# Routing of an expert layer: quarter rows sorted and merged, keys by one-hot products, last gathers between the turns

**Trace summary.** One profiled execution on the slowest core, in us unless ns is written; L12 is line 12 of the kernel. 1 busy time (PEld: TensorE's weight loads), 2 busy tenths in 40 slices (PEclk: granted clock), 3 DMA queues, 4 the chain that ended last, 5 costly groups with the idle time before them and its releaser, 6 DMA issues. The chain is left out here.

```text
span 2106.8 us, 45772 instructions
## 1 busy us (share of the span) xinstructions
PE 1393.7 (66%) x17482; PEld 996.8 (47%) x17482; DVE 1504.7 (71%) x3073; ACT 1022.1 (49%) x1945; POOL 540.9 (26%) x438
## 2 busy tenths in 40 slices
PE   3777888883266068999999999999887200462600
PEld 2444555552266057666777666766665200241400
DVE  2788888883599425677777777877775699994046
ACT  0566666672122012567777777877785000342500
POOL 0244444444000000011211111111221000563756
PEclk8899898996578556989999999999996555676855
DMA  7244444436976636655555665563421060231355
GB/s 123 77 151 151 151 151 150 148 124 130 202 165 157 182 60 154 148 135 149 146 145 144 151 145 150 147 154 93 109 66 53 15 199 0 68 90 48 101 152 186
DMA packets 469430, 267.08 MB, mean 127 GB/s; under 512 B 248096, under 2 KB 452000, under 8 KB 468704
## 3 DMA queue, kind: packets, MB, share of 16 engines
q1 hardware_dynamic: 433248, 226.88, 40.8%
q0 software_dynamic: 8416, 21.28, 3.5%
q10 hardware_dynamic: 27552, 16.00, 3.3%
HBM read 151.34 MB, written 112.72 MB: 125 GB/s over the span
## 5 line engine op out<-in xcount | busy, mean ns | idle before, releaser
L1058 POOL TENSOR_TENSOR pr<-br,wk 128x1024 f32<-128x1024 f32 x64 | 135.8, 2121 | 764.2 <-DVE two L1309 598.8
L448 DVE SCALAR_TENSOR_TENSOR acc<-proj,cw,acc 128x512 f32<-128x512 f32 x288 | 271.1, 942 | 59.9 <-ACT acc L412 51.9
L515 PE MATMUL pP<-hT,wqkv 128*128 128x512 f32 x384 | 215.8, 691 | 66.0 <-ACT acc L412 51.5
L1758 ACT ACTIVATE hgT<-pT,scT 128x128 f32<-128x128 f32 x128 | 51.6, 453 | 263.0 <-PE pT L1740 262.9
L802 PE MATMUL pf<-vwin,band 128*96 128x88 f32 x512 | 79.3, 333 | 94.3 <-DMA band<-taps_d 94.3
L515 PEld LDWEIGHTS pP<-hT,wqkv 128*128 128x128 f32 x384 | 73.7, 213 | 132.0 <-ACT acc L412 57.1
L1158 DVE SCALAR_TENSOR_TENSOR xx<-pU,nrk,kv 128x128 f32<-128x128 f32 x256 | 77.4, 344 | 79.8 <-PE pU L1366 75.0
L1475 PE MATMUL pM<-bT,w1b 128*128 128x512 f32 x256 | 132.1, 642 | 0.0
L802 PEld LDWEIGHTS pf<-vwin,band 128*96 128x96 f32 x512 | 78.4, 198 | 95.1 <-DMA vwin<-qkv_d 50.8
L1366 PEld LDWEIGHTS pU<-state,kq 64*64 64x64 f32 x2048 | 85.8, 149 | 51.9 <-issue 47.7
L1093 ACT ACTIVATE bT<-pX 128x512 f32<-128x512 f32 x128 | 76.4, 597 | 67.8 <-PE pX L1433 67.6
(11 more groups left out here) (226 smaller groups left out, 3789.5 us busy)
## 6 DMA issues: line engine op xcount, KB each, us to landing
qkv_d<-tm SPq DMA_DIRECT2D x48, 512.0 KB, 3.0
qk_d<-sil SPq DMA_DIRECT2D x32, 512.0 KB, 3.9
kv<-qkv_d SPq DMA_DIRECT2D x128, 128.0 KB, 3.3
br<-qkv_d SPq DMA_DIRECT2D x128, 128.0 KB, 3.0
xw<-in_x SPq DMA_DIRECT2D x16, 512.0 KB, 4.8
hT_d<-hT SPq DMA_DIRECT2D x16, 512.0 KB, 3.7
band<-taps_d SPq DMA_DIRECT2D x128, 64.0 KB, 2.1
qT<-qk_d SPq DMA_DIRECT2D x64, 128.0 KB, 3.2
```

The lines of the kernel that those rows point to most:

```text
L448: dve.scalar_tensor_tensor(acc[:, m % 2, :], proj[:, m, at:at + WIN], cw[:, m, tap:tap + 1], acc[:, m % 2, :], ALU.mult, ALU.add).then_inc ...
L515: i = pe.matmul(pP[:, m % 2, :], wqkv[:, k, m // 2, (m % 2) * P:(m % 2 + 1) * P], hT[:, t % 2, k, :], start=(k == 0), stop=(k == KT - 1))
L1058: pool.tensor_tensor(pr[:, :, :, :, :].rearrange("p k h n d -> p (k h n) d"), groups(t), wk[:, t // GT % 2, t % GT, :, :, :].rearrange("p ...
```

**Starting point.**

| what | value |
|---|---|
| median of 3 runs | 2104.33 us (2098.6 to 2108.16) |
| profiled execution: time, span | 2108.59 us, 2106.8 us |
| Sinkhorn ends, first MAX8 of the routing | 1685.14 us, 1685.79 us |
| last gather of tokens issued | 2001.76 us |
| load of the keys issued, keys in use | 2008.18 us, 2014.68 us |
| first of the 64 last gathers | 2017.06 us |
| TensorE busy, granted clock, 1684 to 1800 us | 0.42 us, 0.50 |
| TensorE busy, granted clock, 1920 to 2005 us | 51.94 us, 0.79 |
| VectorE, GpSimd busy, 2018 to 2107 us | 58.22 us, 61.51 us |

**Computes.**

```python
g = jnp.swapaxes(sinkhorn(gate_logits), -1, -2)    # 4 batches x 8 experts = 32 rows of 2048
gv, idx = jax.lax.top_k(g, m)                      # m = 256; equal values: lower index first
hard_gates = (gate_values > 0.5).astype(x.dtype)
routed = xh[bi, hi, routed_indices]
out = jnp.einsum('bhmei,ehio->bhmeo', routed, experts4) * hard_gates[..., None]
y = jnp.zeros_like(xh).at[bi, hi, routed_indices].set(out)   # a token's last expert wins
x = x + gb * y
```

**Change tried.** The 32 rows are cut into quarters of 512 values that lie on all 128 partitions, and each quarter's 256 largest are sorted. Two merges join them, 64 partitions first and then 32: each takes the better of a sorted list and a reversed one (`better_half`) and sorts the outcome in 8 stages (`sort_rest`); each stage also moves the places, with the lower place first among equal values. The key of each token is no longer scattered and reloaded but made by TensorE from one-hot factors (`keys_of`) and read from PSUM. The turns go batch by batch, `hg` has 8 buffers instead of 4, `routed_d` is one tensor for each batch, and the last gathers begin after 40 turns, one after each gather of tokens. The diff, cut to its core:

```diff
+            dve.tensor_copy(by_quarter[:, :, :, :].rearrange("p j s r -> p s j r"),
+                            g3.rearrange("p (s j) r -> p s j r", s=NSEG)).then_inc(s_q.sem, 1)
+            dve.wait_ge(s_t.sem, s_t.at(0))
+            dve.tensor_copy(K.G[:, :], pgt[:, :, :].rearrange("r t p -> r (t p)")).then_inc(s_e.sem, 1)
...
+            for j in range(SEG // P):
+                i = pe.transpose(pgt[:, j, :], by_quarter[:, j, :, :].rearrange("p s r -> p (s r)"), K.ident[:, :])
+            i.then_inc(s_t.sem, 1)
...
+    KEYS, FIRST, SHOW = 12, 40, 46
...
+        def of(t):
+            b, w, e = t // TPR, t % TPR // NE, t % NE
+            return w, b * NE + e, b
+        def by_expert(b):
+            return keys[:, b % 2, 0:NE * TPB].rearrange("p (e t) -> p e t", e=NE)
...
-            all_landed(sp, s_sc, NH * B)
-            sp.dma_start(keys[:, :, :], K.key_d.rearrange("(t p e) o -> p t (e o)", p=P, e=NE)).then_inc(s_kl.sem, 16)
...
+            def winners(t):
+                b = t // TPB
+                after(pool, s_n, b)
+                if t % TPB == 0:
+                    all_landed(pool, s_eo, (b + 1) * TPR)
                 after(pool, s_o, t, 8)
-                pool.indirect_dma_start(og[:, t % 8, :], None, K.routed_d,
+                pool.indirect_dma_start(og[:, t % 8, :], None, K.routed_d[b],
                                         bass.IndirectOffsetOnAxis(ap=rowu[:, t:t + 1], axis=0)).then_inc(s_og[t % 8].sem, 16)
+            pool.wait_ge(s_v.sem, s_v.at(0, B + 1))
+            for u in range(TILES + FIRST):
+                if (t := turn(u, 0, TURNS)) is not None:
+                    w, r, b = of(t)
+                    after(pool, s_tr, t, 8)
+                    pool.indirect_dma_start(hg[:, t % 8, :], None, K.h2_d,
+                                            bass.IndirectOffsetOnAxis(ap=toku[:, w, r:r + 1], axis=0)).then_inc(s_ga[t % 8].sem, 16)
+                if (t := turn(u, FIRST, TILES)) is not None:
+                    winners(t)
...
+            def sort_quarters():
+                for i in range(HT):
+                    eight = slice(i * 8, (i + 1) * 8)
+                    dve.max(top[:, eight], K.G[:, :]).then_inc(s_k.sem, 1)
                     dve.wait_ge(s_k.sem, s_k.at(i, 1))
-                    dve.max_index(K.i8[:, :], K.m8[:, :], K.G[:, :]).then_inc(s_k.sem, 1)
+                    dve.max_index(topi[:, eight], top[:, eight], K.G[:, :]).then_inc(s_k.sem, 1)
                     dve.wait_ge(s_k.sem, s_k.at(i, 2))
...
+                    dve.match_replace(K.G[:, :], top[:, eight], K.G[:, :], -1.0).then_inc(s_k.sem, 1)
+                    dve.wait_ge(s_k.sem, s_k.at(i, 3))
+                dve.wait_ge(s_kv.sem, s_kv.at(0))
+                dve.tensor_scalar(topf[:, :], topi[:, :], basef[:, 0:1], None, ALU.add).then_inc(s_f.sem, 1)
+            def better_half(n, here, there, values, places):
+                z = best[here, 0, :, :]
+                x, ix, o = values[here, :], places[here, :], other[here, :, :]
+                dve.tensor_copy(o[:, 0, :], values[there, ::-1]).then_inc(s_half.sem, 1)
+                dve.tensor_copy(o[:, 1, :], places[there, ::-1]).then_inc(s_half.sem, 1)
+                dve.wait_ge(s_half.sem, s_half.at(n, 2))
+                dve.tensor_tensor(gap[here, 0, :], o[:, 0, :], x, ALU.subtract).then_inc(s_half.sem, 1)
+                dve.tensor_tensor(gap[here, 1, :], ix, o[:, 1, :], ALU.subtract).then_inc(s_half.sem, 1)
+                dve.tensor_tensor(z[:, 0, :], x, o[:, 0, :], ALU.max).then_inc(s_half.sem, 1)
+                dve.wait_ge(s_half.sem, s_half.at(n, 4))
+                dve.scalar_tensor_tensor(order[here, :], gap[here, 0, :], FAR, gap[here, 1, :], ALU.mult, ALU.add).then_inc(s_half.sem, 1)
+                dve.wait_ge(s_half.sem, s_half.at(n, 6))
+                dve.scalar_tensor_tensor(shift[here, :], order[here, :], 0.0, gap[here, 1, :], ALU.is_gt, ALU.mult).then_inc(s_half.sem, 1)
+                dve.wait_ge(s_half.sem, s_half.at(n, 7))
+                dve.tensor_tensor(z[:, 1, :], ix, shift[here, :], ALU.subtract).then_inc(s_half.sem, 1)
+                dve.wait_ge(s_half.sem, s_half.at(n))
+            def sort_rest(n, here):
+                H2 = CAP // 2
+                for i in range(STAGES):
+                    d, g = CAP >> (i + 1), n * STAGES + i
+                    def pairs(m, what, second):
+                        return best[here, m % 2, what, :].rearrange("p (q s d) -> p q s d", s=2, d=d)[:, :, second, :]
+                    def flat(t):
+                        return t.rearrange("p (q d) -> p q d", d=d)
+                    x, z, ix, iz = pairs(i, 0, 0), pairs(i, 0, 1), pairs(i, 1, 0), pairs(i, 1, 1)
+                    gv, gi = flat(gap[here, 0, 0:H2]), flat(gap[here, 1, 0:H2])
+                    dve.tensor_tensor(gv, z, x, ALU.subtract).then_inc(s_st.sem, 1)
+                    dve.tensor_tensor(gi, ix, iz, ALU.subtract).then_inc(s_st.sem, 1)
+                    dve.tensor_tensor(pairs(i + 1, 0, 0), x, z, ALU.max).then_inc(s_st.sem, 1)
+                    dve.tensor_tensor(pairs(i + 1, 0, 1), x, z, ALU.min).then_inc(s_st.sem, 1)
+                    dve.wait_ge(s_st.sem, s_st.at(g, 2))
+                    dve.scalar_tensor_tensor(order[here, 0:H2], gap[here, 0, 0:H2], FAR, gap[here, 1, 0:H2], ALU.mult,
+                                             ALU.add).then_inc(s_st.sem, 1)
+                    dve.wait_ge(s_st.sem, s_st.at(g, 5))
+                    dve.scalar_tensor_tensor(shift[here, 0:H2], order[here, 0:H2], 0.0, gap[here, 1, 0:H2], ALU.is_gt,
+                                             ALU.mult).then_inc(s_st.sem, 1)
+                    dve.wait_ge(s_st.sem, s_st.at(g, 6))
+                    dve.tensor_tensor(pairs(i + 1, 1, 0), ix, flat(shift[here, 0:H2]), ALU.subtract).then_inc(s_st.sem, 1)
+                    dve.tensor_tensor(pairs(i + 1, 1, 1), iz, flat(shift[here, 0:H2]), ALU.add).then_inc(s_st.sem, 1)
+                    dve.wait_ge(s_st.sem, s_st.at(g))
+            def tokens():
+                dve.wait_ge(s_t.sem, s_t.at(0))
                 for b in range(B):
                     r = slice(b * NE, (b + 1) * NE)
...
+                    dve.tensor_scalar(tokf[:, :, r], pt[:, 0, :, r], float(b * L), None, ALU.add).then_inc(s_v.sem, 1)
+                dve.wait_ge(s_v.sem, s_v.at(0, B))
+                dve.tensor_copy(toku[:, :, :], tokf[:, :, :]).then_inc(s_v.sem, 1)
+                dve.tensor_scalar(hot[:, :, :], pt[:, 1, :, :], 0.5, None, ALU.is_gt).then_inc(s_v.sem, 1)
+            def one_hot_rows(w):
+                local = pt[:, 0, w, :]
+                after(dve, s_oh, w, 1)
+                dve.tensor_tensor(past[:, :, :], local.unsqueeze(2).broadcast_to([P, R, TPB + 1]),
+                                  edge[:, :].unsqueeze(1).broadcast_to([P, R, TPB + 1]), ALU.is_ge).then_inc(s_oh.sem, 1)
+                dve.wait_ge(s_oh.sem, s_oh.at(w, 1))
+                dve.tensor_reduce(tilef[:, w, :], past[:, :, 1:TPB], AX, ALU.add).then_inc(s_oh.sem, 1)
+                dve.tensor_tensor(intile[:, w, :, :], past[:, :, 0:TPB], past[:, :, 1:TPB + 1],
+                                  ALU.subtract).then_inc(s_oh.sem, 1)
+                dve.wait_ge(s_oh.sem, s_oh.at(w, 2))
+                dve.scalar_tensor_tensor(rowf[:, w, :], tilef[:, w, :], float(-P), local, ALU.mult, ALU.add).then_inc(s_oh.sem, 1)
+                dve.wait_ge(s_oh.sem, s_oh.at(w, 4))
+                for b in range(B):
+                    r = slice(b * NE, (b + 1) * NE)
+                    dve.tensor_tensor(intile[:, w, r, :], intile[:, w, r, :],
+                                      keyv[:, w, :].unsqueeze(2).broadcast_to([P, NE, TPB]), ALU.mult).then_inc(s_oh.sem, 1)
+                dve.tensor_tensor(inrow[:, w, :, :], rowf[:, w, :].unsqueeze(2).broadcast_to([P, R, P]),
+                                  num[:, :].unsqueeze(1).broadcast_to([P, R, P]), ALU.is_equal).then_inc(s_oh.sem, 1)
+            def winners(b):
+                r = slice(b * TPB, (b + 1) * TPB)
+                after(dve, s_kl, b)
+                dve.tensor_reduce(won[:, r], by_expert(b).rearrange("p e t -> p t e"), AX, ALU.max).then_inc(s_n.sem, 1)
+                dve.wait_ge(s_n.sem, s_n.at(b, 1))
+                dve.tensor_scalar(mask[:, r], won[:, r], 1.0, None, ALU.min).then_inc(s_n.sem, 1)
+                dve.tensor_scalar(rowu[:, r], won[:, r], 1.0, -1.0, ALU.max, ALU.add).then_inc(s_n.sem, 1)
+            sort_quarters()
+            dve.wait_ge(s_f.sem, s_f.at(0))
+            better_half(0, slice(0, P // 2), slice(P // 2, P), top, topf)
+            sort_rest(0, slice(0, P // 2))
+            better_half(1, slice(0, R), slice(R, 2 * R), best[:, STAGES % 2, 0, :], best[:, STAGES % 2, 1, :])
+            sort_rest(1, slice(0, R))
+            tokens()
+            for w in range(NH):
+                one_hot_rows(w)
             for b in range(B):
...
+                winners(b)
...
```

(171 more changed lines are left out.)

**Outcome.** The edit saved 5.9% of the run time.

| what | before | after |
|---|---|---|
| median of 4 runs | 2106.24 us (2098.6 to 2114.35) | 1982.45 us (1967.17 to 1986.86) |
| profiled execution: time, span | 2108.59 us, 2106.8 us | 1967.17 us, 1965.4 us |
| first maximum of the routing | 1685.79 us | 1674.50 us |
| from there to the end of the span | 421.0 us | 290.9 us |

The changed kernel is faster: the ratio is 0.9413, with a 95% interval of 0.9373 to 0.9452, 124 us by the medians. The two profiles differ by 141 us, but 10 us of that lies ahead of the last gates (1641.2 us before, 1631.0 after), in code that is the same in both, and the profiled execution of the changed kernel was the shortest of its four. The stretch from the first maximum to the end tells more: 130 us less.

What follows compares the result with a forecast made beforehand. It took VectorE's sort and merges, then GpSimd's issue of 128 transfers with slower TensorE turns, to bound the routing: turns from about 1805 us plus 182 us, near 1987, with a little for the unseen 1990 us, 8 in 10 between 1966 and 2022.

Steps and rivals of the forecast that it cites:

- The sort: Routing's 32 rounds on 512-long rows over 128 partitions: about 2.3 us a round, 73 us, where before it was 231 us.
- The fixed part of 0.15 us: In each sorting instruction, a length-independent cost taken as 0.15 us; with a quarter of the rest, about 0.68 us.
- The merges: New after the sort, all on the path: 16 stages of eight operations plus 16 operations on 256 values, 45 us.
- The fear that stages with short strides cost twice as much: In the merges, one half of the strongest way to no gain: short-stride stages at double cost, 45 us more.
- The start of the turns: After sort, merges, transposes and token arithmetic, turns can begin at about 1805 us; before, the second half began at 1918.
- TensorE's turns: After the sort, 0.44 + 1.03 us a turn plus 0.7 us or more for key products in 32 turns: 2.2 us.
- the floor of GpSimd's issue: From the turns' start, GpSimd issues 128 transfers at 1.28 us, 164 us; expected to be missed by some 10 us.
- 12 turns: First turns after the sort, counted at 18 us.
- 28 turns with key products: Turns following the first 12, with TensorE's key products slower than a gather: 62 us.
- gathers and last gathers in turn: After those turns, the last 16 token gathers with 16 last gathers between them: 41 us.
- the 40 last gathers left: Near the end, last gathers remaining once token gathers are issued: 52 us.
- the way to no gain: Short-stride merge stages cost double, 45 us more, and TensorE stays at low clock, 60 us more: about 2095 us; slower 0.01.

**Why the prediction was right, and which steps missed.**

It said 1990 us with a range of 1966 to 2022; measured were 1982.45 us.

- **The main cause.** After the sort the kernel is bound by GpSimd, which issues one indirect transfer every 1.26 us, and not by the matrix products. The change takes 157 us from the sort's rounds and gives 37 us back in merges; it also takes 64 of 192 transfers away and the reload of the keys. Only together do the two pay. With the new sort alone the kernel took 2061.86 us, 43 us less than the 2105.3 us of the kernel before beside it, because half of the 128 transfers of gathers and scatters had been hidden behind the old sort and lost their cover. With the new keys and order alone it took 2095.64 us, 10 us less (ratio 0.9919 to 0.9987), because the turns could then begin only when the whole old sort was done. Together they bring 124 us. With the 64 scatters put back beside the new keys it took 2059.1 us, 77 us more than the changed kernel (87 us more from the first maximum to the end): each transfer costs its full time on the path (77 us over 64 is 1.2 us).
- **The sort: right.** Forecast were 2.3 us a round and 73 us; it was 74.1 us. The fixed part of 0.15 us that the forecast took for an instruction was assumed; 2048 and 512 values (2.28 and 0.69 us, 2.27 and 0.69, 2.26 and 0.68) give 0.15 to 0.17 us.
- **The merges: right in kind, too dear by 8 us.** They were put at 45 us, from 426 ns for 256 values and 290 ns for 128. The instructions on 128 values took 280 ns, but one that need not wait starts 200 ns behind the last one, so a stage of eight took 1.96 us instead of 2.3, and both merges took 37 us. The fear that stages with short strides cost twice as much did not come true: all 16 stages run the same instruction in 271 to 284 ns.
- **The start of the turns: right, 9 us too late.** The forecast put it at about 1805 us from a routing start at 1685.5; its terms (73, 45 and 4 us) add up to 1807.5. The first gather was issued at 1787.77 us. Of the difference 11 us are the earlier start of the routing in this execution; from the first maximum it came after 113.3 us instead of 122, from shorter merges and token arithmetic. (The second half of the turns before began at 1921.92 us, not at 1918 as the forecast has it.)
- **TensorE's turns: the step that missed.** Turns with key products were put at 2.2 us and were to outrun the gathers, so that the floor of GpSimd's issue (128 transfers at 1.28 us, 164 us) would be missed by 10 us. Such a turn takes 1.53 us (1861.31 to 1862.84 in the timeline below). The sum of the forecast, 0.44 + 1.03 + 0.7 us, takes each group at its full duration; by their starts, the transposes take 0.21 us, the key products 0.37 us and the four expert products 0.95 us, since each group begins before the one ahead of it has ended. GpSimd at 1.26 us is still the faster of the two. Yet in the changed kernel, where a last gather stands between every two gathers from turn 40 on, it never waited longer than the 0.3 us gap, and with the last gathers put after all turns it fell to TensorE's pace, a gather every 1.53 us, for 11 turns only and waited 3.1 us in all: with 8 buffers it had run ahead. What 4 buffers would do was not tried.

```profile
1861.31 1.11 PE L1847 MATMUL pE<-exw,hgT 128*128 128x256 f32 x4
...
1862.26 0.38 PE L1839 MATMUL pT<-ident,hg 128*128 128x128 f32 x2
...
1862.47 0.52 PE L1823 MATMUL keys<-intile,inrow 128*128 128x16 f32 x4
...
1862.84 1.11 PE L1847 MATMUL pE<-exw,hgT 128*128 128x256 f32 x4
```

- **Why the sum came out near all the same: luck in its terms.** From the first gather to the end the forecast had 182 us and the trace has 177.6 us, but the parts do not agree. GpSimd's issues mark them: the 13th and the 41st gather of tokens, the last of the 24 last gathers that alternate with gathers of tokens, and the first of the 40 that are left.

```profile
1811.03 0.96 POOL L1690 DMA_INDIRECT hg<-h_d,toku  x1 [0.30 <-issue]
...
1846.25 0.95 POOL L1690 DMA_INDIRECT hg<-h_d,toku  x1 [0.30 <-issue]
...
1906.33 0.95 POOL L1682 DMA_INDIRECT og<-routed_d,rowu  x1 [0.30 <-DVE y L1814]
1907.59 1.06 POOL L1682 DMA_INDIRECT og<-routed_d,rowu  x1 [0.31 <-DVE y L1814]
```

| part | forecast, us | trace, us |
|---|---|---|
| 12 turns | 18 | 23.3 |
| 28 turns with key products | 62 | 35.2 |
| gathers and last gathers in turn | 41, for 16 + 16 | 61.3, for 24 + 24 |
| the 40 last gathers left | 52 | 52.7 |
| latency and tail | 9 | 5.1 |

The 28 turns with key products were 27 us too dear. Against that the forecast lost 16 transfers: behind 12 + 28 turns 24 gathers are left and not 16, and its parts hold 112 of the 128 transfers, 20 us too few. With all 128 counted its own prices give 202 us and an end near 2010 us, inside its range but 28 us above the measured time. The third error, 8 us in the first 12 turns, is a cost that it had not seen: two of the first gather issues took 5.06 and 4.63 us instead of 0.95, held up by VectorE's one-hot comparison, which it had booked as running free beside the gathers. With one of the comparison's inputs in PSUM instead of SBUF both fell to 0.95 us and the stretch from the first maximum to the end from 290.9 to 282.6 us.

- **The clock: the way to no gain did not come about.** The granted clock is 0.50 through the sort, in which TensorE was idle, and averages 0.61 in the first 20 us of turns, so mostly the lower level of 1.2 GHz; four products take 1.91 us there at first. From 1807 to 1870 us it is 1.00, the level of 2.4 GHz, and four products take 1.03 to 1.13 us.

```profile
1792.73 1.91 PE L1847 MATMUL pE<-exw,hgT 128*128 128x256 f32 x4
```

- **The alternation of the last gathers.** The prediction had it in its count of the turns (for 16 of the 24), with no price of its own. With the last gathers put after all turns the kernel took 1983.62 us, the same; from the first maximum to the end it took 3.2 us more. As GpSimd issues almost without a pause either way, their order hardly matters.

**What to carry to other kernels.**

When an engine's queue is the limit of a later stage, ask which part of its work was hidden behind the stage that is made faster: it comes back uncovered, and here it ate 70 of the 113 us that the shorter sort had to give (the difference between the kernels with the old and the new sort once keys and order were changed, 2095.64 to 1982.45 us, against 43 us with the keys and order of before). From the first maximum to the end it is 80 of 119 us, and the 64 transfers at 1.28 us that lost their cover make 82. So shorten the hidden work in the same change. Interleaving work on one saturated queue gained 3 us at most here, removing entries from it gained their full time; and of what is said to run "beside" it, see which memory it reads from. When such a forecast is a sum over a queue, count its entries once more: a wrong count can hide a wrong price.

**What the runs showed of the hardware that was not expected.**

- A VectorE instruction with both inputs in SBUF held up the issue of an indirect gather on GpSimd: 5.06 us and 4.63 us beside a comparison of 4.41 us, 0.95 us beside the same comparison with one input in PSUM (one run of that, but the long issues stand in the traces of four kernels). The Trainium skill, page "SBUF — State Buffer", section "Who interferes with whom", says that such an instruction contends with one of GpSimd that reads SBUF; the runs agree with it if the issue of the gather reads SBUF. What it would read there is the list of row numbers; that is argued, not shown. The same section gives as the inferred reason why a probe did not see `tensor_tensor` stall DMAs that it takes only the read interface of the shared pair, while descriptor generation needs the write interface; the indirect gathers of this kernel were held up all the same, and the measurement decides.
- Some of the last gathers, issued while VectorE ran the closing multiplications and additions (0.48 and 0.42 us, inputs in SBUF too), took up to 1.21 us instead of 0.95 us. That this is the same cause on a smaller scale was not tried.
- Two VectorE instructions of 0.28 us of which neither waits for the other start 0.20 us apart, so the sum of durations overstates such a chain by a seventh: 16 stages of eight make 36 us by durations and took 31 us (16 times 1.96).
- The moment at which the routing starts varies between executions of code that is the same up to there: 1674.5, 1686.2 and 1690.8 us in three profiles of kernels that differ only behind it. For a change of a few microseconds the stretch from the first maximum to the end tells more than the whole span.
